# A transformer layer on eight cores: mask additions moved to GpSimd, the start of attention reordered, the residual computed by GpSimd

## The chip, the cores and the metric

The kernel runs on the 8 NeuronCores of one Trainium2 chip. Each core works on one of the 8 batch entries and exchanges nothing with the others. The metric is the device time in microseconds of the slowest core.

## The reference

Four stages are applied to x of 8 x 512 x 512, float32; the change lies wholly in the second. Cut to what matters:

```python
x = rotate(x, theta, phi)                        # pairs of components turned by two angles
emb = silu(sin_emb(timestep)) @ W_ada + b_ada
scale, shift = split(emb)
x = layernorm(x) * (1.0 + scale) + shift
q, k, v = heads(x @ Wq + bq), heads(x @ Wk + bk), heads(x @ Wv + bv)   # 16 heads of 32
scores = q @ k.T / sqrt(32) + attention_bias     # 16 x 512 x 512 per core
scores = where(mask, -inf, scores)
ctx = softmax(scores) @ v
x = x + (ctx @ Wo + bo)
x = x + gelu2((layernorm(x) * g2 + beta2) @ W1 + b1) @ W2 + b2
# then an adapter with a normalization, and a finite-difference step
```

## The kernel before

Products that need precision are made of two parts: a float32 tile is rounded (the "hi" part, ScalarE or VectorE) and the rest is kept (the "lo" part), and hi x hi, hi x lo and lo x hi are summed in PSUM. A projection of q or k for one group of four heads (`project`, L825) is so 12 products of 128x512, and a job of v (`values`, L825 too) as well. In the trace PE is TensorE, DVE VectorE, ACT ScalarE, POOL GpSimd.

The start (up to about 41 us): x is rotated and normalized, turned into columns by TensorE (L954), and scaled. Per tile of 128 of x's 512 features ScalarE writes the hi part `xt[0]` from PSUM (`round_x`, L754); VectorE makes the lo part `xt[1]` in two operations, L535 (PSUM x scale - hi, into `unshifted`, which the trace calls at_rot) and L538 (+ shift). ScalarE then rounds the weights of q (L750), VectorE makes their rest (L541) and casts v's weights (L543), GpSimd makes the rests of k's (L412) and v's weights (L414). TensorE interleaves the first projections of k and q as their operands come, with k in the bank ps_x and q in ps_m, then `round_q`/`round_k` (ACT, L692) and `rest_q`/`rest_k` (DVE, L521) take them to SBUF.

The attention loop runs over 64 units (4 groups of heads x 4 tiles of queries x 4 heads); four units with the same group and tile are a step. Each engine has its own program with a loop over a slot t, and the order in it is written out by hand; what belongs to slot t is given by small functions (`slot_v`, `slot_project`, `slot_taken`, ...). For a step TensorE makes the scores of four heads in four banks (`scores`, L857). The mask is a table of 0 and -1e30 (`masked_add`, bf16). For units in `ON_POOL`, the odd ones from 3 on, GpSimd adds it to the bias tile in SBUF (`masked`, L403); for the others TensorE adds it with one more product, the identity times the table (L863). VectorE then adds scores and bias and takes the row maximum (`bias_and_max`, L563), ScalarE takes the exponential (L709), TensorE turns the tile four slots later (L873), ScalarE or VectorE (L718, L572) copies it out, and TensorE multiplies with v (L889). Between the first two maxima of a step VectorE has two small operations on 128x4 (L589, `join_spoilt`, and L578, `spoil`). The scores of a step wait for all four maxima of the step before.

The bias tiles arrive in a ring of 8 slots, one slot a step: the first eight are issued by the sync engine (SP), the later ones by ScalarE when the step that held the slot has been turned. GpSimd works through its units in their order, ahead of the others.

The residual, scale and shift applied to x in its original order, is made in the first three slots of VectorE's loop, interleaved with the maxima: `scale_residual` (L509, L512) reads the scale and shift rows in the banks ps_p0 and ps_p1, and GpSimd adds bo (L419). The banks are needed for turned tiles, so TensorE's first turns wait for it, as does SP's load of Wo, with three of the bias loads behind it.

W1's four quarters are cast by VectorE (`round_w1`, L603), a tile of 128x512 a slot from slots 14, 30, 43 and 53; their rests are made by GpSimd for the first and the last quarter and by VectorE for the two between (`rest_w1`, L335). The first quarter's rest stands in GpSimd's order ahead of unit 23's mask.

## Time and profile before

| | us |
|---|---|
| median of 3 runs | 303.34 (301.37 to 316.26) |
| profiled execution, slowest core | 302.32 |
| its span from first to last instruction (core 1) | 300.5 |
| spans of the 8 cores | 295.2 to 300.5 |
| TensorE busy | 274.1 (91%) |
| VectorE busy | 219.8 (73%) |
| ScalarE busy | 147.8 (49%) |
| GpSimd busy | 95.2 (32%) |

The profile is of one execution; its times are counted from the span's start. An engine's busy time says little by itself here, as the limits differ by stage: up to about 41 us the start, to about 178 us attention, then the two large products and the adapter. What a row in square brackets shows is the idle time ahead of an instruction and what ended it.

### The profile page before, as it was taken

What the parts mean: (1) busy time and instruction counts of PE and PEld (TensorE: products, weight loads), DVE (VectorE), ACT (ScalarE), POOL (GpSimd) and SP (SyncE); (2) the same over time, 40 slices, a digit from 0 to 9 for tenths busy, and PEclk for the clock granted to TensorE, in tenths of its full rate; (3) what the DMA queues carried; (4) which work ended last, traced back from release to release, by engine and by line L of the source; (5) the groups of instructions that cost most, each with busy time, mean ns of one, the idle gap of its engine ahead of it and who ended that gap; (6) DMA issues with size and microseconds to landing.
All of it is one profiled execution on the core that took longest, in us unless ns stands there. A gap on an engine that the chain in (4) does not pass through costs nothing. (4 is left out here: it accounts for less than half of the span.)

```text
span 300.5 us, 5327 instructions; the slowest of 8 cores (295.2 to 300.5 us)
## 1 busy us (share of the span) xinstructions
PE 274.1 (91%) x1993; PEld 201.7 (67%) x1993; DVE 219.8 (73%) x477; ACT 147.8 (49%) x299; POOL 95.2 (32%) x97
## 2 busy tenths in 40 slices
PE   7995799679897986997999999999999999998994
PEld 7473567457674764654766799888888778786441
DVE  4869549464868797778896971888873898796980
ACT  4578122256866864766888363566662212120212
POOL 1344604970499451200060320000000316254530
PEclk9998799989999997999999999999999999999999
DMA  7999992889778743501303003884408000101104
GB/s 113 372 282 307 290 329 95 264 293 314 231 241 203 205 148 80 202 2 24 119 10 134 0 3 76 270 282 144 138 4 292 22 0 2 36 5 32 38 0 140
DMA packets 20955, 43.16 MB, mean 144 GB/s; under 512 B 1321, under 2 KB 1845, under 8 KB 20802
## 3 DMA queue, kind: packets, MB, share of 16 engines
q1 hardware_dynamic: 16706, 34.43, 36.8%
q10 hardware_dynamic: 4224, 8.39, 9.6%
q8 instruction: 16, 0.26, 0.3%
q14 instruction: 9, 0.07, 0.1%
HBM read 41.74 MB, written 1.05 MB: 142 GB/s over the span
## 5 line engine op out<-in xcount | busy, mean ns | idle before, releaser
L709 ACT ACTIVATE at_probs<-at_probs,at_neg_max 128x512 f32<-128x512 f32 x64 | 46.3, 724 | 22.2 <-DVE at_neg_max L563 22.0
L563 DVE CUSTOM_DVE_ANT_0 at_probs<-shared,at_probs 128x512 f32<-128x512 f32 x48 | 32.8, 682 | 23.1 <-PE shared L863 23.1
L873 PEld LDWEIGHTS at_ps_p<-padded,at_probs 128*128 128x128 f32 x256 | 31.6, 145 | 16.2 <-issue 10.6
L1475 PE MATMUL ff_acc<-weights,ff_act_hi 128*128 128x512 f32 x128 | 42.2, 411 | 0.0
L403 POOL TENSOR_TENSOR at_probs<-at_probs,at_masked_add 128x512 f32<-128x512 f32 x31 | 35.9, 1199 | 19.3 <-DMA at_probs<-in_fside_Bx16xSxS 19.3
L1019 PE MATMUL shared<-h_hi,weights 128*128 128x512 f32 (+1 forms) x152 | 41.2, 357 | 0.3 <-PEq L338 0.3
L873 PE MATMUL at_ps_p<-padded,at_probs 128*128 128x128 f32 x256 | 38.0, 281 | 3.0 <-DVE at_probs_t L572 3.0
L718 ACT COPY at_probs_t<-at_ps_p 128x512 f32<-128x512 f32 x48 | 27.9, 584 | 21.0 <-PE at_ps_p L873 20.8
L1019 PEld LDWEIGHTS shared<-h_hi,weights 128*128 128x128 f32 x152 | 26.9, 188 | 4.6 <-issue 0.5
L825 PE MATMUL at_ps_m<-weights 128*128 128x512 f32 x96 | 29.1, 434 | 0.0
L1475 PEld LDWEIGHTS ff_acc<-weights,ff_act_hi 128*128 128x128 f32 x128 | 23.4, 188 | 6.2 <-issue 1.4
L1019 PE MATMUL shared<-h_lo,weights 128*128 128x512 f32 (+1 forms) x76 | 27.1, 356 | 0.0
L1169 POOL TENSOR_TENSOR x<-x,ff_rows 128x512 f32<-128x512 f32 x4 | 6.3, 1573 | 61.1 <-PE ff_ps_t L1436 61.1
L1475 PE MATMUL ff_acc<-weights,ff_act_lo 128*128 128x512 f32 x64 | 25.3, 395 | 0.0
L335 POOL TENSOR_TENSOR weights<-raw,weights 128x512 fp32r<-128x512 f32 x8 | 10.2, 1280 | 36.6 <-DVE weights L603 36.6
L825 PEld LDWEIGHTS at_ps_m<-weights 128*128 128x128 f32 x96 | 18.2, 204 | 4.2 <-issue 0.8
L1383 ACT ACTIVATE ff_act<-shared,columns 128x512 f32<-128x512 f32 x16 | 11.1, 691 | 19.9 <-PE shared L1019 18.5
L1241 DVE TENSOR_TENSOR ff_act_lo<-ff_act,ff_act_hi 128x512 fp32r<-128x512 f32 x16 | 11.0, 690 | 10.8 <-ACT ff_act_hi L1383 10.7
L825 PE MATMUL at_ps_x<-weights 128*128 128x512 f32 x48 | 13.9, 422 | 4.9 <-DVE weights L538 3.3
L889 PE MATMUL at_ps_x<-at_probs_t,at_v_sb 128*32 128x128 f32 x512 | 17.6, 279 | 0.0
L857 PE MATMUL shared<-at_k_hi,at_q_hi 32*128 32x512 f32 x48 | 8.3, 511 | 9.7 <-DVE at_neg_max L563 9.7
L1019 PEld LDWEIGHTS shared<-h_lo,weights 128*128 128x128 f32 x76 | 14.3, 188 | 2.2
(240 smaller groups left out, 560.6 us busy)
## 6 DMA issues: line engine op xcount, KB each, us to landing
at_probs<-in_fside_Bx16xSxS SPq DMA_DIRECT2D x8, 1024.0 KB, 17.8
at_probs<-in_fside_Bx16xSxS ACTq DMA_DIRECT2D x8, 1024.0 KB, 8.1
raw<-in_L_cond_W SPq DMA_DIRECT2D x6, 1024.0 KB, 6.6
at_w_ada<-in_L_cond_W_ada SPq DMA_DIRECT2D x4, 512.0 KB, 9.5
ff_raw<-in_L_cond_W SPq DMA_DIRECT2D x2, 1024.0 KB, 6.4
x<-in_x SPq DMA_DIRECT2D x2, 512.0 KB, 7.2
at_probs_t<-in_L_cond_Wk SPq DMA_DIRECT2D x1, 1024.0 KB, 13.6
at_ctx_t<-in_L_cond_Wq SPq DMA_DIRECT2D x1, 1024.0 KB, 16.3
```

What stands on the lines that cost most here:

```text
L335: ops.tensor_tensor(shared.slot(q, 1)[:, t, :], raw[:, t, :], shared.slot(q, 0)[:, t, :].bitcast(F32), ALU.subtract).then_inc(shared.w1_sp ...
L403: g_.tensor_tensor(tile, tile, masked_add[:, s % T, :], ALU.add).then_inc(bias_masked, 1)
L563: v.tensor_tensor_reduce(tile, ps_s[head][:, :], tile, -1.0, 3.0e38, ALU.add, ALU.min, neg_max[s % 2][:, head:head + 1]).then_inc(scores_b ...
L709: nc.scalar.activation(tile, tile, ACT.Exp, scale=-1.0, bias=neg_max[s % 2][:, head:head + 1], accum_out=sums[s % 2][:, head:head + 1]).th ...
L718: nc.scalar.copy(probs_t[s % 2][:, head, :, :].rearrange("p t k -> p (t k)"), ps_p[u % 2][:, :]).then_inc(turned_taken[u % 2], 1)
L825: product = nc.tensor.matmul(job_bank(n)[:, :], lhs, rhs, start=(k == 0), stop=(k == len(products) - 1))
L873: last = nc.tensor.transpose(ps_p[u % 2][:, t * P:(t + 1) * P], probs[:, u % RING, t * P:(t + 1) * P], ident[:, :])
L889: last = nc.tensor.matmul(ps_ctx[s % 2][head * DH:(head + 1) * DH, :], v_sb[:, t, col:col + DH], probs_t[s % 2][:, head, t, :], start=(t = ...
L1019: last = nc.tensor.matmul(shared.banks[i % SCORE_BANKS][:, tokens], lhs, rhs, start=(k == 0 and tokens.start == 0), stop=(k == len(pairs) ...
L1241: v.tensor_tensor(acts[1][:, i, :], act32[:, i % 2, :], acts[0][:, i, :].bitcast(F32), ALU.subtract).then_inc(act_split, 1)
L1383: nc.scalar.activation(out, ps_f[i % 3][:, :], ACT.Gelu_apprx_sigmoid, bias=columns[:, COL_B1 + i:COL_B1 + i + 1]).then_inc(gelu_made, 1)
L1475: last = nc.tensor.matmul(acc[n % 2][:, :], lhs, rhs, start=(i == 0 and k == 0), stop=(i == FT - 1 and k == 2))
```

## The change

- **Mask.** `ON_POOL` keeps the odd units from 3 in the first half (15 of them) and has all 32 units of the second half. GpSimd so adds the mask of 47 units where it had 31, and TensorE's mask products of units 32, 34, ..., 62 are gone, 16 in number.
- **x's lower halves.** After each hi part ScalarE makes shift - hi into `unshifted`; VectorE makes the lo part in one operation with the PSUM bank as a source: bank x scale + that.
- **First projections.** TensorE makes all of k's products for the first group, with two small warm-up products after some of them, then all of q's. k's bank is always ps_x and q's ps_m now; warm-up products write into the last score bank.
- **Second projections.** Those of the second group, k ahead of q, both stand behind the first scores (q's stood ahead of them); rounding and rests follow in slot 1.
- **Residual.** ScalarE copies the scale and shift rows from PSUM to `g2` and `beta2`, whose own values are loaded later. GpSimd adds bo to the shift row once, then has a multiplication and an addition per tile, one such operation behind each of its first nine masks. TensorE's first turns wait for the copies alone.
- **Loads.** The bias loads 5 to 7 and the experts' are issued without a wait; Wo's load, and what is behind it on SP, waits for the residual.

```diff
@@ -76,7 +76,7 @@
...
-JOB_X, JOB_Q0, JOB_K0 = 0, T, T + 1
+JOB_X, JOB_FIRST = 0, T
...
@@ -105,7 +105,7 @@
 
     if g == 1:
 
-        return range(which - 1, which)
+        return range(0, 1)
...
@@ -132,15 +132,24 @@
...
-ON_POOL = range(3, UNITS, 2)
+ON_POOL = tuple(range(3, UNITS // 2, 2)) + tuple(range(UNITS // 2, UNITS))
 
 
 def job_q(g):
-    return JOB_QK + 2 * (g - 2) if g >= 2 else JOB_Q0 + 2 * g
+    return JOB_QK + 2 * (g - 2) if g >= 2 else JOB_FIRST + 2 * g + 1
 
 
 def job_k(g):
-    return job_q(g) + 1
+    return JOB_QK + 2 * (g - 2) + 1 if g >= 2 else JOB_FIRST + 2 * g
+
+
+def nth_q(g):
+
+    return T + 2 * g + (1 if g >= 2 else 2)
+
+
+def nth_k(g):
+    return T + 2 * g + (2 if g >= 2 else 1)
 
...
@@ -276,6 +285,8 @@
...
+        scale_kept, shift_kept = g2, beta2
+
...
@@ -317,13 +328,13 @@
...
-            if n < JOB_Q0:
+            if n < JOB_FIRST:
                 return (ps_m, ps_s[2], ps_s[1], ps_s[0])[n]
             if n >= JOB_O[0]:
                 return (ps_m, ps_p[0], ps_m, ps_p[1], ps_s[GH - 1], ps_p[0], ps_m, ps_x)[n - JOB_O[0]]
             if n >= JOB_QK:
                 return ps_m
-            return (ps_m, ps_x, ps_x, ps_m, ps_x, ps_m, ps_x, ps_m)[n - JOB_Q0]
+            return (ps_x, ps_m)[(n - JOB_FIRST) % 2]
...
@@ -367,12 +378,11 @@
...
-                    if s == 4:
-                        sp.wait_ge(residual_scaled, T)
-                        sp.dma_start(wo[:, :, :], by_tiles("L1_cond_Wo")).then_inc(wo_in, 16)
-                    if s == 5:
-                        sp.dma_start(shared.ids[:, :], a["expert_ids"].partition_broadcast(P)).then_inc(shared.expert_in, 16)
-                        sp.dma_start(shared.experts[:, :, :], a["experts_t"]).then_inc(shared.expert_in, 16)
+                sp.dma_start(shared.ids[:, :], a["expert_ids"].partition_broadcast(P)).then_inc(shared.expert_in, 16)
+                sp.dma_start(shared.experts[:, :, :], a["experts_t"]).then_inc(shared.expert_in, 16)
+
+                sp.wait_ge(residual_made, T)
+                sp.dma_start(wo[:, :, :], by_tiles("L1_cond_Wo")).then_inc(wo_in, 16)
...
@@ -412,16 +422,33 @@
...
-                pool.wait_ge(rows_in, 16)
-                for t in range(T):
-
-                    pool.wait_ge(residual_scaled, t + 1)
-                    g_.tensor_tensor(x1[:, t, :], x1[:, t, :], bo, ALU.add).then_inc(residual_made, 1)
+
+                def in_order(row):
+                    return row.rearrange("p (f c) -> p f c", c=4)
+
+                def residual(n):
+
+                    if n == 0:
+                        pool.wait_ge(rows_in, 16)
+                        pool.wait_ge(rows_copied, 2)
+                        g_.tensor_tensor(shift_kept, shift_kept, bo, ALU.add).then_inc(residual_chain, 1)
+                        return
+                    t = (n - 1) // 2
+                    pool.wait_ge(residual_chain, n - t)
+                    if n % 2:
+                        pool.wait_ge(job_taken, JOB_X + DT)
+                        g_.tensor_tensor(in_order(unshifted[:, t, :]), x1[:, t, :].rearrange("p (c f) -> p f c", c=4),
+                                         in_order(scale_kept), ALU.mult).then_inc(residual_chain, 1)
+                    else:
+                        g_.tensor_tensor(x1[:, t, :], unshifted[:, t, :], shift_kept, ALU.add).then_inc(residual_made, 1)
+
                 pool.wait_ge(mask_made, 1)
-                for u in ON_POOL:
+                for n, u in enumerate(ON_POOL):
                     if u == W1_FIRST_REST:
                         rest_w1(pool, nc.gpsimd, 0)
                     masked(u)
+                    if n <= 2 * T:
+                        residual(n)
...
@@ -499,18 +526,6 @@
...
-                def scale_residual(t):
-
-                    if t == 0:
-                        dve.wait_ge(job_taken, JOB_X + DT)
-                    v.tensor_tensor(in_order(unshifted[:, t, :]), x1[:, t, :].rearrange("p (c f) -> p f c", c=4),
-                                    in_order(scale_row[:, :]), ALU.mult).then_inc(residual_chain, 1)
-                    dve.wait_ge(residual_chain, t + 1)
-                    v.tensor_tensor(x1[:, t, :], unshifted[:, t, :], shift_row[:, :], ALU.add).then_inc(residual_scaled, 1)
...
                 take_columns()
                 for t in range(DT):
-                    dve.wait_ge(rounded, t + 1)
-                    v.scalar_tensor_tensor(unshifted[:, t, :], job_bank(JOB_X + t)[:, :], cond_cols[:, t:t + 1],
-                                           xt[0][:, t, :].bitcast(F32), ALU.mult, ALU.subtract).then_inc(unshifted_made, 1)
                     dve.wait_ge(unshifted_made, t + 1)
-                    v.tensor_scalar(xt[1][:, t, :], unshifted[:, t, :], cond_cols[:, DT + t:DT + t + 1], None, ALU.add).then_inc(job_taken, 1)
+                    v.scalar_tensor_tensor(xt[1][:, t, :], job_bank(JOB_X + t)[:, :], cond_cols[:, t:t + 1],
+                                           unshifted[:, t, :], ALU.mult, ALU.add).then_inc(job_taken, 1)
...
                 v.tensor_copy(wv[0], raw_v).then_inc(values_rounded, 1)
+                rest_k(0)
                 rest_q(0)
-                rest_k(0)
...
@@ -637,9 +650,6 @@
...
-                    if t < LAST:
-                        for i in range(t, T if t == LAST - 1 else t + 1):
-                            scale_residual(i)
...
@@ -649,7 +659,10 @@
                         spoil(step)
                     if t % GH == GH - 1 and 0 <= step < STEPS:
                         invert(step)
-                    for g in range(1, GROUPS):
+                    if t == slot_taken(1, 1):
+                        rest_k(1)
+                        rest_q(1)
+                    for g in range(2, GROUPS):
...
@@ -758,15 +771,24 @@
                 act.wait_ge(cond_taken, 2)
                 for t in range(DT):
                     round_x(t)
+                    act.wait_ge(rounded, t + 1)
+                    nc.scalar.activation(unshifted[:, t, :], xt[0][:, t, :].bitcast(F32), ACT.Identity, scale=-1.0,
+                                         bias=cond_cols[:, DT + t:DT + t + 1]).then_inc(unshifted_made, 1)
                 round_weights(raw_in[0], raw_q, wq, DH ** -0.5)
                 act.wait_ge(mask_landed, 16)
                 nc.scalar.activation(masked_add[:, :, :], mask_in[:, :, :], ACT.Identity, scale=MASKED).then_inc(mask_made, 1)
                 nc.scalar.activation(unused[:, :], shared.power[:, :], ACT.Exp)
                 act.wait_ge(chain, 15)
+                round_k(0)
                 round_q(0)
-                round_k(0)
+
+                nc.scalar.copy(scale_kept, scale_row[:, :]).then_inc(rows_copied, 1)
+                nc.scalar.copy(shift_kept, shift_row[:, :]).then_inc(rows_copied, 1)
                 for t in range(UNITS + TAKE):
-                    for g in range(1, GROUPS):
+                    if t == slot_taken(1, 1):
+                        round_k(1)
+                        round_q(1)
+                    for g in range(2, GROUPS):
...
@@ -866,7 +888,7 @@
                 def turn(u):
                     pe.wait_ge(probs_ready, u + 1)
                     if u < 2:
-                        pe.wait_ge(residual_scaled, T)
+                        pe.wait_ge(rows_copied, 2)
...
@@ -928,7 +950,7 @@
                 def keep_warm(count):
 
                     for _ in range(count):
-                        nc.tensor.matmul(ps_ctx[0], ident[:, :], ident[:, :], start=True, stop=True)
+                        nc.tensor.matmul(ps_s[GH - 1][:, 0:P], ident[:, :], ident[:, :], start=True, stop=True)
...
@@ -955,18 +977,33 @@
...
-                for which, landed in ((1, KEYS_ROUNDED), (0, QUERIES_ROUNDED)):
-                    pe.wait_ge(weights_rounded, landed)
-                    for t in range(DT):
-                        pe.wait_ge(rounded, t + 1)
-                        project(which, 0, t, t + 1)
-                    for t in range(DT):
-                        pe.wait_ge(job_taken, JOB_X + t + 1)
-                        project(which, 0, DT + t, DT + t + 1)
-                for which in range(2):
-                    pe.wait_ge((queries_split, keys_split)[which], 1)
-                    project(which, 0, 2 * DT)
-                for t in range(-1, slot_o(LAST) + 1):
+
+                def first_products(w):
+                    return [[(w[i][:, t, 0:P], xt[j][:, t, :]) for t in range(DT)] for i, j in HI_LO]
+
+                high, low_x, low_w = first_products(wk)
+                keys = high + low_x[:2] + low_w + low_x[2:]
+                pe.wait_ge(weights_rounded, KEYS_ROUNDED)
+                for t in range(DT):
+                    pe.wait_ge(rounded, t + 1)
+                    job(job_k(0), keys, t, t + 1)
+                    keep_warm(KEEP_WARM)
+                for t in range(2):
+                    pe.wait_ge(job_taken, JOB_X + t + 1)
+                    job(job_k(0), keys, DT + t, DT + t + 1)
+                    keep_warm(KEEP_WARM)
+                pe.wait_ge(keys_split, 1)
+                job(job_k(0), keys, DT + 2, 2 * DT + 2)
+                for t in range(2, DT):
+                    pe.wait_ge(job_taken, JOB_X + t + 1)
+                    job(job_k(0), keys, 2 * DT + t, 2 * DT + t + 1)
+                    keep_warm(KEEP_WARM)
+                queries = sum(first_products(wq), [])
+                pe.wait_ge(weights_rounded, QUERIES_ROUNDED)
+                job(job_q(0), queries, 0, 2 * DT)
+                pe.wait_ge(queries_split, 1)
+                job(job_q(0), queries, 2 * DT)
+                for t in range(slot_o(LAST) + 1):
...
@@ -982,7 +1019,10 @@
                         for j in range(T):
                             if 0 <= t - slot_oa(stage, j) < len(OUTPUT_GROUPS[stage]):
                                 output_a(stage, j, t - slot_oa(stage, j))
-                    for g in range(1, GROUPS):
+                    if t == slot_project(1, 1)[0]:
+                        project(1, 1)
+                        project(0, 1)
+                    for g in range(2, GROUPS):
```

TensorE before, from the warm-up products at the end of the turns of x to the second step's first scores. at_ps_x takes k's first products and at_ps_m q's:

```order
L931 MATMUL at_ps_x<-padded 128x128 x12
L825 MATMUL at_ps_x<-weights 128x512 x8
L825 MATMUL at_ps_m<-weights 128x512 x12
L825 MATMUL at_ps_x<-weights 128x512 x16
L857 MATMUL shared<-at_k_hi,at_q_hi 128x512 x3
L863 MATMUL shared<-at_masked_add,at_ident_bf 128x512 x3
L825 MATMUL at_ps_m<-weights 128x512 x12
L825 MATMUL at_ps_x<-weights 128x512 x12
L825 MATMUL at_ps_m<-weights 128x512 x12
L825 MATMUL at_ps_x<-weights 128x512 x12
L857 MATMUL shared<-at_k_hi,at_q_hi 128x512 x3
```

The third row is q's first projection, and the fourth holds the end of k's (4) and all of q's second (12), ahead of the first scores.

TensorE after, the same stretch:

```order
L953 MATMUL at_ps_s<-padded 128x128 x12
L847 MATMUL at_ps_x<-weights 128x512
L953 MATMUL at_ps_s<-padded 128x128 x2
L847 MATMUL at_ps_x<-weights 128x512
...
L847 MATMUL at_ps_x<-weights 128x512 x5
...
L847 MATMUL at_ps_m<-weights 128x512 x12
L879 MATMUL shared<-at_k_hi,at_q_hi 128x512 x3
...
L885 MATMUL shared<-at_masked_add,at_ident_bf 128x512 x3
L847 MATMUL at_ps_x<-weights 128x512 x12
L847 MATMUL at_ps_m<-weights 128x512 x12
L847 MATMUL at_ps_x<-weights 128x512 x12
L847 MATMUL at_ps_m<-weights 128x512 x12
L847 MATMUL at_ps_x<-weights 128x512 x12
L879 MATMUL shared<-at_k_hi,at_q_hi 128x512 x3
```

k's products (at_ps_x) now come first, with warm-up products between, q's twelve (at_ps_m) follow, and the scores come right behind; behind the mask products of the first step stand five jobs of twelve (k, q, three of v) where there were four.

GpSimd before, from the rests of k's and v's weights to the end of its masks in the loop; at_rows in the third row is bo:

```order
L412 TENSOR_TENSOR weights<-at_probs_t,weights 128x2048
L414 TENSOR_TENSOR weights<-at_probs_t,weights 128x2048
L419 TENSOR_TENSOR x<-x,at_rows 128x512 x4
L403 TENSOR_TENSOR at_probs<-at_probs,at_masked_add 128x512 x10
L335 TENSOR_TENSOR weights<-raw,weights 128x512 x4
L403 TENSOR_TENSOR at_probs<-at_probs,at_masked_add 128x512 x21
L335 TENSOR_TENSOR weights<-raw,weights 128x512 x4
```

GpSimd after; at_rows is here the kept scale or shift, and at_rot is `unshifted`:

```order
L422 TENSOR_TENSOR weights<-at_probs_t,weights 128x2048
L424 TENSOR_TENSOR weights<-at_probs_t,weights 128x2048
L413 TENSOR_TENSOR at_probs<-at_probs,at_masked_add 128x512
L434 TENSOR_TENSOR at_rows<-at_rows 128x512
L413 TENSOR_TENSOR at_probs<-at_probs,at_masked_add 128x512
L440 TENSOR_TENSOR at_rot<-x,at_rows 128x512
L413 TENSOR_TENSOR at_probs<-at_probs,at_masked_add 128x512
L443 TENSOR_TENSOR x<-at_rot,at_rows 128x512
...
L413 TENSOR_TENSOR at_probs<-at_probs,at_masked_add 128x512
L346 TENSOR_TENSOR weights<-raw,weights 128x512 x4
L413 TENSOR_TENSOR at_probs<-at_probs,at_masked_add 128x512 x37
L346 TENSOR_TENSOR weights<-raw,weights 128x512 x4
```

The first mask now comes ahead of the residual, whose nine operations alternate with the first ten masks; the masks behind the first L335 group rise from 21 to 37.

## Rows read from the trace of the kernel before

**Rows 1.** The page, part 2: TensorE's busy tenths in 40 equal slices of the span
```profile
PE   7995799679897986997999999999999999998994
```
**Rows 2.** Timeline of TensorE, 30 to 57: start us, us, operation, [idle before <-releaser]
```profile
30.17 4.80 PE L825 MATMUL at_ps_m<-weights 128*128 128x512 f32 x12
...
37.44 3.06 PE L825 MATMUL at_ps_x<-weights 128*128 128x512 f32 x12 [1.56 <-DVE at_k_lo L521]
40.42 0.50 PE L857 MATMUL shared<-at_k_hi,at_q_hi 32*128 32x512 f32 x3
...
50.76 2.88 PE L825 MATMUL at_ps_x<-weights 128*128 128x512 f32 x12
56.21 0.50 PE L857 MATMUL shared<-at_k_hi,at_q_hi 32*128 32x512 f32 x3 [2.57 <-DVE at_neg_max L563]
```
**Rows 3.** Timeline of VectorE, 22 to 37
```profile
22.62 3.35 DVE L538 TENSOR_SCALAR weights<-at_rot,at_cond_cols 128x512 fp32r<-128x512 f32 x1
...
29.04 0.49 DVE L538 TENSOR_SCALAR weights<-at_rot,at_cond_cols 128x512 fp32r<-128x512 f32 x1
29.44 2.28 DVE L541 SCALAR_TENSOR_TENSOR weights<-at_ctx_t,weights 128x2048 fp32r<-128x2048 f32 x1
...
36.63 0.75 DVE L521 SCALAR_TENSOR_TENSOR at_k_lo<-at_ps_x,columns,at_k_hi 128x512 fp32r<-128x512 f32 x1
```
**Rows 4.** Timeline of ScalarE, 20 to 26
```profile
20.98 0.76 ACT L754 ACTIVATE weights<-at_ps_m,at_cond_cols 128x512 fp32r<-128x512 f32 x1
...
23.63 1.91 ACT L750 ACTIVATE weights<-at_ctx_t 128x2048 fp32r<-128x2048 f32 x1
```
**Rows 5.** Timeline of GpSimd, 21 to 109
```profile
21.15 4.55 POOL L412 TENSOR_TENSOR weights<-at_probs_t,weights 128x2048 fp32r<-128x2048 f32 x1 [3.34 <-ACT weights L750]
32.94 4.56 POOL L414 TENSOR_TENSOR weights<-at_probs_t,weights 128x2048 fp32r<-128x2048 f32 x1 [7.25 <-DVE weights L543]
...
54.16 11.22 POOL L403 TENSOR_TENSOR at_probs<-at_probs,at_masked_add 128x512 f32<-128x512 f32 x10
78.06 1.28 POOL L335 TENSOR_TENSOR weights<-raw,weights 128x512 fp32r<-128x512 f32 x1 [12.68 <-DVE weights L603]
...
84.38 14.61 POOL L403 TENSOR_TENSOR at_probs<-at_probs,at_masked_add 128x512 f32<-128x512 f32 x13
...
106.19 2.74 POOL L403 TENSOR_TENSOR at_probs<-at_probs,at_masked_add 128x512 f32<-128x512 f32 x2 [3.71 <-DMA at_probs<-in_fside_Bx16xSxS]
```
**Rows 6.** Groups by line of VectorE: busy us, mean ns of one, idle before them
```profile
L563 DVE CUSTOM_DVE_ANT_0 at_probs<-shared,at_probs 128x512 f32<-128x512 f32 x48 | 32.8, 682 | 23.1 <-PE shared L863 23.1
...
L603 DVE CAST weights<-raw 128x512 fp32r<-128x512 f32 x16 | 10.2, 641 | 0.0
...
L578 DVE TENSOR_SCALAR at_spoilt<-at_neg_max 128x4 f32<-128x4 f32 x16 | 6.0, 376 | 0.0
```
**Rows 7.** Lines L603 and L578: ns min/median/max, first and last start us
```profile
L603 DVE CAST weights<-raw x16: 412/420/1385, 77.6 to 154.4; 128x512 fp32r<-128x512 f32 x16
...
L578 DVE TENSOR_SCALAR at_spoilt<-at_neg_max x16: 155/163/1206, 58.2 to 163.3; 128x4 f32<-128x4 f32 x16
```
**Rows 8.** Timeline of VectorE at 106
```profile
106.28 1.62 DVE L335 TENSOR_TENSOR weights<-raw,weights 128x512 fp32r<-128x512 f32 x1
```
**Rows 9.** Timeline of TensorE: first rows of steps 8 and 9, mask products of step 15
```profile
106.25 0.50 PE L857 MATMUL shared<-at_k_hi,at_q_hi 32*128 32x512 f32 x3 [1.01 <-DVE at_neg_max L563]
...
116.29 0.80 PE L857 MATMUL shared<-at_k_hi,at_q_hi 32*128 32x512 f32 x3 [2.55 <-DVE at_neg_max L563]
...
158.39 0.60 PE L863 MATMUL shared<-at_masked_add,at_ident_bf 128*128 128x512 bf16 x2
158.83 1.04 PE L873 MATMUL at_ps_p<-padded,at_probs 128*128 128x128 f32 x8
```
**Rows 10.** Windows: us, then busy us of each engine, granted clock, DMA share, GB/s
```profile
30.00:41.00 11.00, 9.44 (x40) 6.96 (x40) 4.37 (x4) 1.85 (x3) 4.56 (x1) 0.81 0.99 300
...
65.00:73.00 8.00, 8.00 (x83) 6.03 (x79) 3.63 (x13) 5.09 (x14) 0.38 (x1) 0.79 1.03 333
```

10 lines of the change are left out of this document (4 added, 6 removed).

## The prediction

> **What bounds the kernel now.** I read the page's strip of busy tenths first [rows 1], a slice being 7.5 us. TensorE (PE) stands at 9 in nearly every slice from the twentieth on, so through the end of attention (about 178 us) and all that follows it is the bound, and after attention the change edits nothing: whatever reaches that point earlier or later reaches the end by as much. The thin places are slices 4 and 5 (the first projections), 8 and 9 (the first steps of attention), and single slices up to the nineteenth. Those stretches I then read in order of time, engine by engine.
>
> In the start, TensorE's rows [rows 2] show three things. The twelve products at 30.17 take 4.80 us, where the twelve of a values job at 50.76 take 2.88. The projection of q for the second group (37.44, 3.06 us) stands ahead of the first scores (40.42), though no unit of the first sixteen uses it. And TensorE idles 2.57 us before the second step's scores (56.21), waiting for VectorE (DVE). VectorE's rows [rows 3] give one cause of the late start: of the four operations L538 that write x's lower halves the first takes 3.35 us and the last 0.49. ScalarE (ACT) has done its rounding by 23.6 [rows 4], so that wait isn't its. GpSimd's rows [rows 5] lay the reason beside it: its 128x2048 subtraction runs from 21.15 to 25.70, and the slow L538 ends at 25.97, just behind it.
>
> The same pair meets again in the loop. VectorE's cast L603 has a mean of 641 ns over 16 [rows 6] where its shortest is 412; the 128x4 operation L578 has a mean of 376 where its shortest is 155 [rows 7]. The casts lose (641 - 420) x 16 = 3.5 us, L578 (376 - 163) x 16 = 3.4 us against their medians, and single ones of L335 run to 1.62 [rows 8]. All of it falls where GpSimd adds masks. Operations of VectorE that read PSUM don't show it: L563 has a mean of 682 over 48 [rows 6], those beside GpSimd's 13 masks in a row (84.38, 14.61 us [rows 5]) among them.
>
> Last, the pace of the loop: step 8 begins at 106.25 and step 9 at 116.29 [rows 9], 10.0 us with TensorE idle for 2.55 at its end; it is the step in which VectorE splits W1's second quarter.
>
> **The start.** Before, x's lower halves are done at 29.53 (29.04 + 0.49). Now ScalarE makes shift minus x's rounded half: per tile a rounding (0.76) and a second operation of the same shape from SBUF, taken at the same price, which waits for the first: about 1.5 us a tile from 20.98, the last at 27.1. VectorE then needs one operation with a PSUM source (0.75, as L521 [rows 3]) for each: the last at 28.0. ScalarE's q weights move from 25.5 to 27.1 + 1.91 = 29.0; VectorE splits them in 2.28 [rows 3]: 31.4. Casting wv and GpSimd's second subtraction (32.94 [rows 5]) keep their place. TensorE does all of k first (needs 28.0, done about 29.5), then q: eight products from 29.1, at 2.88/12 = 0.24 each 1.9 us, and four behind 31.4: 32.6. Rounding (0.7), rest (0.75) and hand-overs (0.1 each) follow: the first scores at 34.7. At the slow rate of 4.80/12 = 0.40 the queries end near 35.2 and scores begin at 37.3. Before, with a granted clock of 0.81 over 30 to 41 [rows 10], the rate was the slow one, after TensorE had waited for the lower halves; this wait shrinks and warm-up products stand between the k products, so I take a value near the fast end, 35.3.
>
> From the first scores to the second's TensorE had 13.22 us of work (40.42 to 50.76 + 2.88) and 2.57 of waiting. The work gains the one projection moved behind the scores, 2.95: 16.2 us. Does VectorE keep up? It loses eight residual operations; four maxima (0.68), two rests (0.75) and three additions to v of the same size are 6.3 us in 16; each values job waits for a bank two jobs back. GpSimd's first mask is now ahead of the residual: 37.5 + 1.1, against 54.16. So the wait goes, and nothing is late next: scores of step 1 at 35.3 + 16.2 = 51.5 against 56.21, **-4.7** (bounds: 34.7 gives -5.3, 37.3 gives -2.7). The two copies of rows on ScalarE (at most 0.76 each, as a rounding from PSUM) start with the rest of q on VectorE and end while the first scores are made.
>
> In 65 to 73 the granted clock is 0.79 with TensorE busy throughout [rows 10], a mean between its two levels of 2.4 and 1.2 GHz; the 2.57 us of idleness came before. At full clock the stretch would save 0.21 x 8 = 1.7. I take half, **-0.8** (0 to -1.7).
>
> **The residual on GpSimd.** One addition, four multiplications and four additions stand alone among the first nine masks, nine operations where four were. An addition costs what L335 costs, 1.28 [rows 5]. A multiplication with a strided source is not in the trace on this engine; its bounds are a mask's 1.12 and the whole 4.55 of L412, which is four times the size. I take 1.3, by the nearest row. From 37.5: ten masks at 1.12, five additions and four multiplications end at 60; with 4.55 each, at 73. GpSimd's next work, L335, waited 12.68 us and began at 78.06 [rows 5], some 73.4 now. So it costs nothing at either end. Wo's load, which waits for it now, is used from unit 37 on (past 110 us), and loads 5 to 7 of the bias are no longer behind the residual. Loads of W1 behind it wait for L335 anyway.
>
> **The mask of the second half.** Sixteen mask products leave TensorE. A pair takes 0.44 (158.39 to 158.83 [rows 9]), so 8 x 0.44 = 3.5 us where TensorE binds; where VectorE binds, its first unit starts some 0.33 earlier; in step 8, which VectorE binds throughout, nothing. I take **-2.8** (-2.0 to -3.5).
>
> GpSimd gets sixteen masks more. Does it stay ahead? Slots 8 to 11 had landed by the time it reached them, for its 13 masks from 84.38 end with unit 47 and show no wait; four masks take 4.5 us, less than a step. From 73.4 come four L335 (6.4, as before), five masks (5.6) and the four of slot 8: done near 90, 11 us before unit 32 wants it. So no unit waits for GpSimd. But it is then busy without a gap from about 80 to beyond 122, where before it ran 13 masks and then bursts of two (106.19 [rows 5]). Every VectorE operation from SBUF to SBUF in that time waits.
>
> The Trainium skill ("SBUF — State Buffer", section "SBUF: two separate sides") has the rule for it: VectorE in a two-port mode or with two SBUF inputs, and GpSimd, take a shared pair of ports as an exclusive lock for the whole instruction, so the later one stands still. By that rule the new form of x's lower halves escapes, which the 0.75 above has already, while both operations between a step's first two maxima (L589, L578), the casts and L335 are all exposed, each to up to one mask.
>
> By rows: in the burst at 106.19 an L335 took 1.62, twice what any 128x512 operation of VectorE takes unblocked [rows 3, 8], and the longest cast has 1.385 for 0.412. So an operation that follows a blocked one pays about 0.97, and the first of a group half a mask, 0.56. In units 30 to 34 stand eight casts and rests and one pair, in groups of 1, 2, 4, 2, 1: 1.1 + 3.1 + 3.5 = 7.7 us, against two groups of two in the two bursts before, about 3.1; step 8 had hardly any slack, so I put +4.1 of the 4.6 on the path. Step 7's pair and cast add 1.0, also before an idle wait of TensorE. Steps 9 to 11 add three pairs and a few casts, 3 to 5 us of VectorE, most in its waits for scores; I pass on 0.7. Together **+5.8**. Bounds: 0, if TensorE's new slack takes all; above, that price of 3.1 us for the four masks of two bursts on each of sixteen, 12.4, and a little for the residual, 13.
>
> **The sum** is made against the profiled execution, 302.32 us (span 300.5 and 1.8 around it), which is 1.0 under the median of three, 303.34: 302.3 - 4.7 - 0.8 - 2.8 + 5.8 = 299.8. Against the median that is 1.2% less.
>
> **The rivals.**
> A, the stalls are hidden. For: VectorE waited 23.1 us for scores over the loop [rows 6], and the residual has left it. Against: step 8 had no such wait. With +0.6 for the stalls and -3.2 for the masks: 302.3 - 4.7 - 0.8 - 3.2 + 0.6 = 294.2. Chance 0.27.
> B, slower: GpSimd's unbroken masks hold VectorE up wherever it works in SBUF. Place: steps 5 to 11; price: about 13 us on the path (the upper bound). It decides as soon as the stalls on the path exceed 8.3 us, the three gains together. 302.3 - 4.7 - 0.8 - 2.0 + 13 = 307.8. For: 10.0 us in step 8 after four masks. Against: steps without casts have waits for scores in which a pair disappears. Chance 0.10.
> C, the start doesn't come earlier: q's products run at the slow rate and ScalarE's doubled work sets the order; -2.0 there and no clock gain: 302.3 - 2.0 - 2.8 + 5.8 = 303.3. For: a granted clock of 0.8 in this stretch today, and ScalarE on the path. Chance 0.13.
> My forecast has 0.50.
>
> **How the numbers follow.** A measurement of this kernel can tell about 2% from no change, 6.1 us: below 297.3 is faster, above 309.4 slower. A lies mostly below the first (0.23 of its 0.27) and the low flank of the forecast adds 0.06; above the second lies only B's upper part, 0.04. That is 0.29, 0.67 and 0.04. The range is 293.5 to 306.0: down to A, and up past C, with most of B and the sum of all the good ends (291.8) left out.
>
> **What would show it.** Right: x's lower halves in four operations of 0.75 with the last near 28; first scores at 35, second step's near 51.5 with no wait; no bf16 products after unit 31; GpSimd unbroken from 80 to beyond 120; means of L578's and L603's successors well above 376 and 641 ns; step 8 at 12 us or more. Wrong: first scores after 37 (C); step 8 under 9 us with those means high (A); a maximum waiting for a mask of GpSimd, which I exclude; steps 9 to 11 longer than before (B); or residual multiplications above 4.55 us.

## The result

The changed kernel takes 315.91 us (median of 4 runs, 314.84 to 320.54), the kernel before 302.93 beside it (301.37 to 316.26). The ratio is 1.0438, with a 95% interval of 1.0381 to 1.0495: slower, where the prediction had 299.8 and a range up to 306.0. In a program on eight cores the cores of one die are slow in some executions whatever the kernel; the ratios leave such executions out, and where too few others exist (e2, e3, e7, e8 and e12 to e14 below) single times, or spans of the cores that are not slow, stand in place of a median.

The profiled execution of the changed kernel has a span of 314.5 us on its slowest core. Its page, part 2, answers to [rows 1]; a slice is 7.9 us:

```profile
PE   7899799389879308899799999999999799999994
...
PEclk9999999969999955999999999999999999999999
```

TensorE's row has one deep hole, 3 and 0 in slices 14 and 15 (102 to 118 us), with the granted clock at 5 in its second half and just behind it. A second, shallower one is the 3 in slice 8 (55 to 63). Neither stands in [rows 1].

The start is close to the forecast. TensorE, 31 to 52, against [rows 2]:

```profile
31.91 3.01 PE L847 MATMUL at_ps_m<-weights 128*128 128x512 f32 x12
36.58 0.51 PE L879 MATMUL shared<-at_k_hi,at_q_hi 32*128 32x512 f32 x3 [1.66 <-DVE at_q_lo L536]
...
51.89 0.50 PE L879 MATMUL shared<-at_k_hi,at_q_hi 32*128 32x512 f32 x3
```

The second step's scores begin at 51.89, where they began at 56.21 and had waited 2.57. The last operation that makes one of x's lower halves, and the window from 30 to 41 with its granted clock (1.00, 0.81 in [rows 10]):

```profile
28.33 0.75 DVE L550 SCALAR_TENSOR_TENSOR weights<-shared,at_cond_cols,at_rot 128x512 fp32r<-128x512 f32 x1 [0.67 <-ACT at_rot L775]
```

```profile
30.00:41.00 11.00, 9.34 (x54) 7.15 (x53) 6.24 (x8) 6.43 (x10) 7.36 (x4) 1.00 0.97 292
```

Then comes VectorE, 53 to 118, against [rows 7] (L591 was L578, L602 was L589):

```profile
53.83 7.91 DVE L591 TENSOR_SCALAR at_spoilt<-at_neg_max 128x4 f32<-128x4 f32 x1
61.65 0.68 DVE L565 TENSOR_TENSOR at_v_sb<-at_ps_m,at_rows 128x512 f32<-128x512 f32 x1
...
89.11 0.86 DVE L602 TENSOR_TENSOR at_recip<-at_recip,at_spoilt 128x4 f32<-128x4 f32 x1
89.90 1.21 DVE L591 TENSOR_SCALAR at_spoilt<-at_neg_max 128x4 f32<-128x4 f32 x1
...
102.89 14.95 DVE L602 TENSOR_TENSOR at_recip<-at_recip,at_spoilt 128x4 f32<-128x4 f32 x1
117.76 0.16 DVE L591 TENSOR_SCALAR at_spoilt<-at_neg_max 128x4 f32<-128x4 f32 x1
```

Two operations of 128x4, whose usual length is 0.16 us, take 7.91 and 14.95 us. GpSimd in the same time, against [rows 5]:

```profile
38.15 1.17 POOL L413 TENSOR_TENSOR at_probs<-at_probs,at_masked_add 128x512 f32<-128x512 f32 x1
39.28 1.29 POOL L434 TENSOR_TENSOR at_rows<-at_rows 128x512 f32<-128x512 f32 x1
...
41.66 1.57 POOL L440 TENSOR_TENSOR at_rot<-x,at_rows 128x512 f32<-128x512 f32 x1
...
60.56 1.15 POOL L413 TENSOR_TENSOR at_probs<-at_probs,at_masked_add 128x512 f32<-128x512 f32 x1
...
85.42 32.39 POOL L413 TENSOR_TENSOR at_probs<-at_probs,at_masked_add 128x512 f32<-128x512 f32 x29
```

Residual and first masks run from 38.15 to 60.56 + 1.15 = 61.71 without a pause (and without one behind the 128x2048 subtraction L424, which began at 33.64); the first long operation of VectorE ends at 53.83 + 7.91 = 61.74. The 29 masks end at 85.42 + 32.39 = 117.81; the second ends at 102.89 + 14.95 = 117.84. So each ends with GpSimd's whole unbroken run, and not with the mask under way. Yet L602 at 89.11 and L591 at 89.90 were over after about one mask or less, during the same run. Below, a "run" of GpSimd is such an unbroken row of operations; a VectorE operation is "held" when it stands still beside it, and "let in" when it goes on. TensorE pays for both long ones:

```profile
63.68 1.09 PE L895 MATMUL at_ps_p<-padded,at_probs 128*128 128x128 f32 x4 [6.23 <-DVE at_probs_t L585]
...
117.89 0.66 PE L919 MATMUL at_ps_x<-padded,at_recip 128*32 128x128 f32 x8 [12.86 <-DVE at_recip L602]
```

I call the first block 1 and the second block 2. They are no accident of one core: on all eight L591 takes 7.9 to 8.4 us there, and L602 15.0 to 16.0. The windows, against [rows 10], give the granted clock around them, the last figure but two: 0.75 in 65 to 73, in which TensorE is busy throughout, just after the idle 6.23 us.

```profile
65.00:73.00 8.00, 8.00 (x78) 5.88 (x79) 3.63 (x13) 4.75 (x13) 0.00 (x0) 0.75 0.86 212
100.00:140.00 40.00, 25.30 (x249) 17.52 (x248) 34.96 (x59) 18.35 (x45) 23.42 (x21) 0.79 0.31 94
```

VectorE's groups by line, against [rows 6], show where a mean misleads:

```profile
L576 DVE CUSTOM_DVE_ANT_0 at_probs<-shared,at_probs 128x512 f32<-128x512 f32 x48 | 32.7, 683 | 17.3 <-PE shared L885 13.9 <-PE shared L879 3.4
L602 DVE TENSOR_TENSOR at_recip<-at_recip,at_spoilt 128x4 f32<-128x4 f32 x16 | 19.5, 1220 | 0.0
L591 DVE TENSOR_SCALAR at_spoilt<-at_neg_max 128x4 f32<-128x4 f32 x16 | 12.4, 776 | 0.0
L616 DVE CAST weights<-raw 128x512 fp32r<-128x512 f32 x16 | 9.8, 614 | 0.0
```

The casts, which carried most of my estimate, have a mean of 614 ns (641 before); the maxima, which read PSUM, are untouched at 683. Two executions out of 32 of the smallest operations are the long ones.

How the loss grows is seen at the first score product of each step, which the timelines of TensorE give. After, block 2 lies in step 7:

```profile
100.94 0.51 PE L879 MATMUL shared<-at_k_hi,at_q_hi 32*128 32x512 f32 x3
...
121.48 0.80 PE L879 MATMUL shared<-at_k_hi,at_q_hi 32*128 32x512 f32 x3 [1.03 <-DVE at_neg_max L576]
...
131.84 0.50 PE L879 MATMUL shared<-at_k_hi,at_q_hi 32*128 32x512 f32 x3 [0.81 <-DVE at_neg_max L576]
```

| scores of step | before, core 1 | after, core 5 | difference |
|---|---|---|---|
| 0 | 40.42 | 36.58 | -3.8 |
| 1 | 56.21 | 51.89 | -4.3 |
| 2 (behind block 1) | 64.12 | 64.81 | +0.7 |
| 7 | 99.90 | 100.94 | +1.0 |
| 8 (behind block 2) | 106.25 | 121.48 | +15.2 |
| 9 | 116.29 | 131.84 | +15.5 |
| end of the span | 300.5 | 314.5 | +14.0 |

Looked at again, the kernel before had such a long wait too, on one core of eight. Its core 5, VectorE at 94:

```profile
94.10 3.85 DVE L589 TENSOR_TENSOR at_recip<-at_recip,at_spoilt 128x4 f32<-128x4 f32 x1
```

and GpSimd of that core, whose 13 masks end at 83.34 + 14.58 = 97.92, as this operation does (97.95):

```profile
83.34 14.58 POOL L403 TENSOR_TENSOR at_probs<-at_probs,at_masked_add 128x512 f32<-128x512 f32 x13
```

### The profile page after: what moved, and what is told of

The parts are those of the page before. It is cut to its first block and busy times, and to the rows that moved or that the text cites. A ratio compares the mean times of both kernels' runs of the same rounds, so it can differ in the third digit from the quotient of the medians.

```text
span 314.5 us, 5378 instructions; the slowest of 8 cores (309.6 to 314.5 us)
## 1 busy us (share of the span) xinstructions
PE 274.2 (87%) x2009; PEld 204.7 (65%) x2009; DVE 229.7 (73%) x465; ACT 152.1 (48%) x305; POOL 120.5 (38%) x118
## 5 line engine op out<-in xcount | busy, mean ns | idle before, releaser
L413 POOL TENSOR_TENSOR at_probs<-at_probs,at_masked_add 128x512 f32<-128x512 f32 x47 | 54.3, 1184 | 19.5 <-DMA at_probs<-in_fside_Bx16xSxS 19.5
L895 PE MATMUL at_ps_p<-padded,at_probs 128*128 128x128 f32 x256 | 40.5, 292 | 8.4 <-DVE at_probs_t L585 8.4
L1059 PE MATMUL shared<-h_hi,weights 128*128 128x512 f32 (+1 forms) x152 | 41.2, 357 | 0.3 <-PEq L349 0.3
L847 PE MATMUL at_ps_m<-weights 128*128 128x512 f32 x96 | 27.6, 416 | 0.0
L346 POOL TENSOR_TENSOR weights<-raw,weights 128x512 fp32r<-128x512 f32 x8 | 10.3, 1283 | 35.3 <-DVE weights L616 35.3
L602 DVE TENSOR_TENSOR at_recip<-at_recip,at_spoilt 128x4 f32<-128x4 f32 x16 | 19.5, 1220 | 0.0
L847 PEld LDWEIGHTS at_ps_m<-weights 128*128 128x128 f32 x96 | 17.1, 193 | 3.3 <-issue 0.8
L919 PE MATMUL at_ps_x<-padded,at_recip 128*32 128x128 f32 x128 | 6.7, 282 | 12.9 <-DVE at_recip L602 12.9
L953 PE MATMUL at_ps_s<-padded 128*128 128x128 f32 x102 | 16.4, 314 | 1.6 <-POOL eps L399 1.6
L953 PEld LDWEIGHTS at_ps_s<-padded 128*128 128x128 f32 x102 | 15.9, 229 | 2.4 <-POOL eps L399 1.6
```

What stands on the lines that cost most here:

```text
L413: g_.tensor_tensor(tile, tile, masked_add[:, s % T, :], ALU.add).then_inc(bias_masked, 1)
L602: v.tensor_tensor(recip[s % 2][:, :], recip[s % 2][:, :], spoilt[s % 2][:, :], ALU.add).then_inc(recip_ready, 1)
L847: product = nc.tensor.matmul(job_bank(n)[:, :], lhs, rhs, start=(k == 0), stop=(k == len(products) - 1))
L895: last = nc.tensor.transpose(ps_p[u % 2][:, t * P:(t + 1) * P], probs[:, u % RING, t * P:(t + 1) * P], ident[:, :])
L953: nc.tensor.matmul(ps_s[GH - 1][:, 0:P], ident[:, :], ident[:, :], start=True, stop=True)
L1059: last = nc.tensor.matmul(shared.banks[i % SCORE_BANKS][:, tokens], lhs, rhs, start=(k == 0 and tokens.start == 0), stop=(k == len(pairs) ...
```

## The experiments

The theory: while GpSimd's operations follow each other without a pause, a VectorE operation with its operands in SBUF can be held until the pause. Its rivals: each wait is for one mask and the loss is the sum of many; it is the count of masks; it is the particular operation. A "gap" below is made by letting GpSimd wait for the signal of its own previous operation before the next. It leaves GpSimd idle for about 0.08 us and makes a mask come about every 1.25 us (e3) instead of every 1.12.

**Which part of the change: e1 and e2.** e1 is the changed kernel with the old mask units, e2 the kernel before with the new ones.

```diff
-ON_POOL = tuple(range(3, UNITS // 2, 2)) + tuple(range(UNITS // 2, UNITS))
+ON_POOL = range(3, UNITS, 2)
```

(e2 is the same line the other way round, in the kernel before.)

> The changed kernel with the old set of masked units (31, odd ones only); everything else of the change stays. Theory 1 (a VectorE operation from SBUF waits until GpSimd's unbroken run of operations ends, once the run is long): the run of masks behind the first quarter of W1 is 13 or so again, so the block of 15 us on L602 goes, and the block of 7.9 us on L591, which lies in the run of masks and residual, stays. Time 315.9 - 15 + some 3.5 for the 16 mask products = about 303 to 305. Theory 2 (each mask costs VectorE the same small wait, wherever it stands): 16 masks of 47 gone take a third of the loss of 13 us: about 311. Theory 3 (the slowdown is the doubled work at the start or the residual): stays at 314 or more.

> The kernel before with the new set of masked units alone (47). Theory 1: GpSimd's run behind the first quarter of W1 has 29 masks, and a VectorE operation that comes after its twelfth is held to the run's end, 10 to 16 us; the early run (10 masks) holds nothing long. Time 303 + 12 to 16 - 3.5 = 311 to 316. Theory 2: 16 masks more at about 0.3 us of wait each, less 3.5: 303 to 305. Theory 3: 300 to 303.

e1: 302.82 us, ratio 1.0019 (0.9982 to 1.0056). Block 2 is gone (one core has a wait of 3.85 us there, as one core had before), but block 1 stays at 7.9 us on all eight cores, and TensorE's idle time with it, as its row shows:

```profile
62.84 1.09 PE L895 MATMUL at_ps_p<-padded,at_probs 128*128 128x128 f32 x4 [6.25 <-DVE at_probs_t L585]
```

So the old masks give back 315.91 - 302.82 = 13.1 us, near the 12.9 for which TensorE waits in block 2. e2 has a block of 13.4 to 15.3 us on seven cores. Five of these have spans of 309.0 to 311.4 us, where the kernel before has 295.2 to 300.5, as theory 1 expected. Core 7 let the same operation in, and its span is 301.5 us. Core 0 and core 7, at the same place:

```profile
101.19 14.98 DVE L589 TENSOR_TENSOR at_recip<-at_recip,at_spoilt 128x4 f32<-128x4 f32 x1
```

```profile
101.96 0.46 DVE L589 TENSOR_TENSOR at_recip<-at_recip,at_spoilt 128x4 f32<-128x4 f32 x1
```

One program, one execution, two outcomes. The masks alone make block 2, and the rest of the change, with the residual among its masks, makes block 1.

**A gap before every GpSimd operation: e3.** The arithmetic and the order stay the same.

```diff
+                    if 0 < n <= 2 * T + 1 and n % 1 == 0:
+                        if n % 2 == 0 or n == 1:
+                            pool.wait_ge(residual_chain, n // 2 + 1)
+                        else:
+                            pool.wait_ge(residual_made, (n - 1) // 2)
+                    elif n and n % 1 == 0:
+                        pool.wait_ge(bias_masked, n)
                     masked(u)
                     if n <= 2 * T:
+                        if n % 1 == 0:
+                            pool.wait_ge(bias_masked, n + 1)
                         residual(n)
```

(`n % 1 == 0` holds for every n.)

> The changed kernel in which each mask and each residual operation of GpSimd first waits for the signal of the one before it, so that between any two of them the engine is idle for about 0.1 us; the work is the same. Theory 1 in the form that GpSimd keeps the port as long as its next operation is ready: no wait of VectorE is longer than about 1.5 us, both long blocks go, 23 us of blocks become some 10 us of short ones, and the time falls to 294 to 300. Rival (the block depends on how much GpSimd does without a real pause, not on the hand-over from one operation to the next): the run is as long as before, the blocks stay at 8 and 15 us, and the time is 315 to 318.

It takes 297.38 and 298.01 us, 18 us below the changed kernel. No VectorE operation beside a mask or the residual takes over 1.7 us on any core, although GpSimd is as busy as in the changed kernel (122.8 us on the slowest core, 120.5 there). The groups of L611 (the join, L602) and L600 (L591), against 1220 and 776 ns:

```profile
L611 DVE TENSOR_TENSOR at_recip<-at_recip,at_spoilt 128x4 f32<-128x4 f32 x16 | 5.6, 353 | 0.0
...
L600 DVE TENSOR_SCALAR at_spoilt<-at_neg_max 128x4 f32<-128x4 f32 x16 | 4.2, 263 | 0.0
```

So it is the pause that releases VectorE, and not a smaller load on GpSimd.

**Fewer gaps: e4, e5, e6.** A gap at every fourth, eighth and sixteenth mask: e3 with `n % 4`, `n % 8` and `n % 16` in place of `n % 1`.

> The changed kernel in which only every fourth of GpSimd's masks (and the residual operation behind it) waits for the operation before. Theory 1: a block ends at the next such gap, so none is longer than about 5 us (four masks) in the long run and about 9 in the first one, where residual operations lie between; time between that of the kernel with all waits and 315.9, about 297 to 303. Rival (as above): 315 to 318.

> The changed kernel with a gap in GpSimd's order at every eighth mask only (and at the residual operation behind the first). Runs without a gap are eight masks long in the loop and some 15 operations in the residual's stretch. Theory 1a (a run of GpSimd lets VectorE in between two operations up to about its eleventh, then not until the run ends): in the long stretch no wait over 1.7 us; in the residual's stretch a block of up to 3 us may stand, as its operations 12 to 15 lie before the gap. Time near that with a gap at every fourth, 298 to 300. Theory 1b (a run lets VectorE in only by chance): some waits of 3 to 9 us, time 300 to 306.

> As before with a gap at every sixteenth mask. Theory 1a: VectorE's first operation from SBUF that comes after about the eleventh of a run waits for the run's end, at most some 5 us in the long stretch, and in the residual's stretch the block of 7.9 us is back nearly whole, as the gap at the sixteenth mask comes after it; time 302 to 308. Rival (the block has nothing to do with gaps and only with the number of masks): as the changed kernel, 314 to 317.

e4: ratio 0.9897 (0.983 to 0.9964), no such operation over 1.7 us. e5: 0.9985 (0.9947 to 1.0023), and block 1 is back on all cores at 4.6 to 4.7 us, cut short by the gap but longer than the 3 us that theory 1a allowed. e6: 1.0206 (1.0137 to 1.0275), with block 1 at 8.0 to 8.1 us on all cores, and 5.7 us in the long stretch on one. L600 (L591) on core 0 of e5, then of e6:

```profile
51.87 4.64 DVE L600 TENSOR_SCALAR at_spoilt<-at_neg_max 128x4 f32<-128x4 f32 x1
```

```profile
51.92 8.09 DVE L600 TENSOR_SCALAR at_spoilt<-at_neg_max 128x4 f32<-128x4 f32 x1
```

The operation starts at the same time in both. It is held for what is left of the run: the operation under way and three more of 15 in e5, six more of 18 in e6. This is the plainest evidence that the end of the run lets it in.

**The gaps with the old masks: e7.** e3 with the one line of e1.

> The changed kernel with a gap before each of GpSimd's operations and the old 31 masked units. Compared with the kernel with all gaps and 47 masks (about 297.7) it gives the net worth of the 16 masks without long blocks: 3.5 us of mask products come back, and the short waits in steps 6 to 10 shrink by what I had put at 5.8 us. If both were sized rightly the time is 295.5; if the short waits are hidden, 299 to 301.

Four executions take 294.58 to 297.38 us, ratio 0.9813 (0.975 to 0.9876): about 1.9% below the kernel before, with the interval wholly below 1. It has the start and the residual of the change, without block 1. The spans of its eight cores are 287.2 to 292.7 us.

**Without the small operations: e8.** Spoil and join are left out, that is the term which they add to the reciprocals of the sums; `invert` signals `recip_ready` itself.

```diff
-                    if t % GH == 0 and 1 <= step <= STEPS:
-                        join_spoilt(step - 1)
-                    if t % GH == 0 and 0 <= step < STEPS:
-                        spoil(step)
```

> The changed kernel without VectorE's two 128x4 operations per step (spoil and join, which spread a non-finite maximum; they are left out). Theory 1 (any VectorE operation with its operands in SBUF is held, those with a PSUM source never): the block of 7.9 us goes, since no other operation from SBUF lies in that run, and the block of 15 us moves to the next one, the cast of W1 in unit 30, some 2 to 3 us later, so 12 to 13 us; time 303 to 307. Rival (the small operations themselves are at fault): both blocks go, 293 to 298.

Block 1 is gone, and the time is 305.25 us in a single execution. Block 2 moved to a cast, on all eight cores, 13.7 to 13.8 us. VectorE of core 0, and GpSimd's run, which ends at 110.85; the cast ends at 111.13, and its own 0.41 us are in that:

```profile
97.37 13.76 DVE L616 CAST weights<-raw 128x512 fp32r<-128x512 f32 x1
```

```profile
78.43 32.42 POOL L413 TENSOR_TENSOR at_probs<-at_probs,at_masked_add 128x512 f32<-128x512 f32 x29
```

It isn't one form: a cast is held as the join was. But not every operation from SBUF to SBUF is. The reciprocal of 128x4 (L598 after), once a step, was never held: 2048 executions over all traces, 812 of them begun beside a working GpSimd, took 156 to 178 ns.

**Asking often: e9 and e12.** Theory 1b was that a VectorE that often has an operation which could be held (that "asks" often) is let in each time. e9 adds a 128x1 operation behind each maximum, e12 one of 128x4, outputs unread.

```diff
+                    if t < UNITS:
+                        v.tensor_scalar(probe[:, t:t + 1], step_x[:, 0:1], 40.0, None, ALU.mult)
```

and in e12:

```diff
+                    if t < UNITS:
+                        v.tensor_scalar(probe[:, 4 * (t % 8):4 * (t % 8) + 4], cond_cols[:, 0:4], 40.0, None, ALU.mult)
```

> The changed kernel with one more VectorE operation on 128x1, from SBUF to SBUF, behind each of the 64 maxima. GpSimd's order has no gap. Theory 1b (what shuts VectorE out is a long run of GpSimd in which VectorE has not asked for about five operations): VectorE now asks every 1 to 2 us, so it is let in each time, the blocks of 7.9 and 15 us go, and each request in a run costs up to one mask, some 0.6 to 1.05 us: 35 requests beside masks, 25 us of VectorE, time 305 to 325 without any wait over 2 us. Theory 1a (after about the eleventh operation of a run nothing is let in until it ends, whatever went before): a block of 8 us or more stands in each long run, at the first request behind its eleventh operation, and the second is longer than 15 us; time 320 or more.

> The changed kernel with one more VectorE operation in each of the 64 units: a tensor_scalar of 128x4 from SBUF to SBUF, the form of the operation that stood still for 7.9 us (the 128x1 one of the run before never took more than 0.154 us, so it never had to wait and its run said nothing on this). Nobody reads its output. Theory 1b, a GpSimd that is asked often for its turn keeps giving it: every one of these waits for at most one mask (up to 1.3 us), no wait over 1.7 us remains, and the time falls under 310 in spite of some 45 waits of 0.6 us on VectorE. Rival, being asked often changes nothing and from about the 11th operation of an unbroken GpSimd run on any such operation may be held to its end: one of the new operations or of the old ones stands still for 6 to 9 us in the residual stretch and for 13 to 22 us in the 29 masks, now possibly earlier since there are more candidates, and the time is 316 to 325. Rival, the wait comes earlier still: a new operation right behind the run's start is held for all of its 32 us, time over 325.

e9: ratio 1.0533 (1.0474 to 1.0591), and both blocks stay, 5.6 to 6.9 and 13.2 to 15.8 us. I first took this for the fall of theory 1b. It was an error of mine: the 128x1 operations had a minimum, median and maximum of 141, 148 and 154 ns on core 1, right in front of the 15.82 us of the join. This form is never held, so e9 doesn't ask more often.

```profile
101.60 0.15 DVE L655 TENSOR_SCALAR at_probe<-at_step_x 128x1 f32<-128x1 f32 x1
101.67 15.82 DVE L603 TENSOR_TENSOR at_recip<-at_recip,at_spoilt 128x4 f32<-128x4 f32 x1
```

The 128x4 form does wait. In e12 the long run of masks holds nothing on any core: some 20 short waits each, no operation over 1.5 us. In the residual stretch one added operation is held on six cores for 9.4 to 11.3 us, and on the other two for 2.4. Spans are 305.1 to 311.6 us (309.6 to 314.5 in the changed kernel). So theory 1b came out in the long run of masks, and not in the sparser stretch, which is what e13 and e14 were for.

**Asking more often, or once a step: e13 and e14.** e13 adds such operations behind `rest_k(1)`, `rest_q(1)` and each `take_v` too; e14 has one per step alone.

```diff
                         rest_k(1)
+                        asked = asked + 1; v.tensor_scalar(probe[:, 4 * (asked % 16):4 * (asked % 16) + 4], cond_cols[:, 0:4], 40.0, None, ALU.mult)
                         rest_q(1)
+                        asked = asked + 1; v.tensor_scalar(probe[:, 4 * (asked % 16):4 * (asked % 16) + 4], cond_cols[:, 0:4], 40.0, None, ALU.mult)
...
                         take_v(t - slot_v(0))
+                        asked = asked + 1; v.tensor_scalar(probe[:, 4 * (asked % 16):4 * (asked % 16) + 4], cond_cols[:, 0:4], 40.0, None, ALU.mult)
```

e14, against e12:

```diff
-                    if t < UNITS:
+                    if t < UNITS and t % GH == 2:
```

> The run before, with further such 128x4 operations behind the rests of the second k and q and behind each addition to v, so that in the residual stretch too VectorE asks at least every 3 us. Over the traces so far, an operation asking less than 5 us after VectorE last had its turn was let in 374 times and held 4 times, at 5 to 6 us 62 and 25 times, above 8 us 0 and 50 times. Theory 2, the time since VectorE's last turn decides: no operation on any core waits over 1.7 us, neither in the residual stretch nor in the 29 masks, and the undisturbed cores have spans of 303 to 308 us (the added operations cost VectorE some 30 us of waits of up to 1.1 us). Rival, the residual stretch has a reason of its own (its mixture of lengths, or the 128x2048 subtraction at its head): six or more cores again have one operation held for 9 to 12 us there.

> The changed kernel with one added 128x4 operation per step, behind its third maximum: 16 in all, so that in the loop the interval between VectorE's turns is at most some 4 us where it was 5.08 from the pair to the next join. Theory 2, the time since the last turn decides: none of the 29 masks' stretch holds an operation (block 2 gone on all eight cores), the first block stays (its interval from 33.6 to 53.8 us is cut only to some 6 to 10, held 7 us or more), the time near 304, as with the old masks. Rival, it is the distance into GpSimd's unbroken run: block 2 stays, 12 to 17 us, at the 14th to 18th operation, and the time is 314 to 318.

e13: the long run holds nothing again. In the residual stretch three cores hold an operation for 7.4 to 11.7 us and five have none over 1.9; neither expectation (none; six or more) came out. e14: block 1 as expected, 7.9 to 8.1 us on all cores. Block 2 is gone on three cores and there on five, 12.5 to 15.6 us, so neither of its expectations came out whole. Cores 3 and 0 show that no rule of mine decides it. On both the run begins with the last L347, and the join comes 19.57 and 19.58 us into it and 2.6 us after the end of VectorE's last operation of a form that waits, the added one:

```profile
103.88 0.76 DVE L603 TENSOR_TENSOR at_recip<-at_recip,at_spoilt 128x4 f32<-128x4 f32 x1
```

```profile
103.26 14.09 DVE L603 TENSOR_TENSOR at_recip<-at_recip,at_spoilt 128x4 f32<-128x4 f32 x1
```

Core 3 has a span of 304.9 us and core 0 one of 310.4. Single executions took 318.98 us (e13) and 318.22 (e14).

**Gaps elsewhere: e10 and e11.** e10 is the kernel before with a gap before each mask, e11 is e4 with the old masks.

```diff
+                    if n:
+                        pool.wait_ge(bias_masked, n)
                     masked(u)
```

> The kernel before with a gap before each of GpSimd's masks and nothing else. One core of eight showed a block of 3.8 us in the run of 13 there; the gaps take it away, and the others lose nothing: 301 to 303, no difference that can be measured. This says how much of the gain over the kernel before is due to the gaps alone. Rival: the short waits shrink too, 297 to 300.

> The changed kernel with the old 31 masked units and a gap at every fourth mask. Runs of four to seven operations let VectorE in; so it should be as fast as the one with a gap before each operation, 295 to 298, as GpSimd is not what ends there.

e10: ratio 0.9976 (0.9939 to 1.0012): gaps by themselves gain next to nothing, so most of e7's gain is the change's. e11: 0.9852 (0.9818 to 0.9885), 299.98 us beside 304.8. Against the expectation six cores still have an operation held for 2.3 to 3.6 us in the residual stretch, in a run of only 7, as on core 3:

```profile
53.66 3.60 DVE L600 TENSOR_SCALAR at_spoilt<-at_neg_max 128x4 f32<-128x4 f32 x1
```

**All runs together.** Over the traces of these 16 kernels and all their cores I took each VectorE operation that ran at least 0.04 us above its form's shortest and began during a GpSimd run of more than one operation. 105 took over 1.6 us more. Of these, 104 were let in 0.12 to 0.13 us ahead of the end of GpSimd's run (their own end less their form's shortest length). The other one, in e13, waited 1.7 us.

Of the attention's operations among them 1157 had at least two GpSimd operations still to come. Those among a run's first ten were let in 685 times and held twice, the later ones let in 373 times and held 97. For these it matters how long VectorE had been away. When its last operation of a form that waits had ended under 5 us ago, 317 were let in and 13 held; at 5 us and more, 56 and 84.

## Why the prediction was wrong

**The start** went by the forecast's mechanism, and its size came out in part by luck. x's lower halves come in four operations of 0.75 on VectorE, the last at 28.33 + 0.75 = 29.1 (forecast 28.0). The first scores were late, 36.58 against 35.3: q's twelve products began only at 31.91, behind the last of k's, and I had eight of them done by 31.0. They ran at the fast rate, 3.01 us for twelve, with a granted clock of 1.00. From their end to the scores I had put 2.1 us, more than the terms named there add up to; it took 1.7. Then TensorE needed 51.89 - 36.58 = 15.3 us to the second step's scores where I had 16.2, and that gave most of the delay back: 51.89 against 51.5, with no wait, -4.3 where I had -4.7. With the clock term that is -5.5 forecast. e7, which has the start and the residual and no block, measures (1 - 0.9813) x 302.9 = 5.7, some 0.7 of it perhaps by the gaps (e10).

**The clock** term rests on one core. On core 1, which I had read, the low window was 65 to 73. On core 5 of the same execution it was 57 to 65 (0.84), and 65 to 73 was at full clock with TensorE as busy:

```profile
65.00:73.00 8.00, 8.00 (x96) 5.71 (x89) 3.85 (x14) 5.66 (x15) 0.00 (x0) 1.00 1.01 345
```

Each of the eight cores had 0.79 to 0.85 in one of these two windows or both. In e7 five cores have 1.00 in both, and three still have 0.79, now in 57 to 65, the slowest among them:

```profile
57.00:65.00 8.00, 6.29 (x46) 4.29 (x48) 4.87 (x16) 3.99 (x10) 7.53 (x7) 0.79 0.80 283
65.00:73.00 8.00, 8.00 (x110) 6.08 (x106) 4.20 (x14) 5.72 (x16) 0.07 (x1) 1.00 0.90 238
```

In the changed kernel, with block 1, all eight are low in both, 0.62 to 0.88 and 0.69 to 0.89. So the -0.8 did not come there, and whether the start alone would bring it is not settled.

**The residual on GpSimd, "it costs nothing at either end", is the first step that failed.** Its own sizes were fair: multiplications 1.55 us for 1.3, the end at 61.7 for 60. But I checked only that GpSimd would be done in time, not what an unbroken 23 us of it does to VectorE beside it. I gave this stretch "a little" in a bound; it costs block 1, for which TensorE waits 6.2 us. From step 1 to step 2 the changed kernel needs 12.9 to 13.4 us on its eight cores, e7 7.9. e1, which has this block alone, prices it against e7: (1.0019 - 0.9813) x 302.9 = 6.2 us.

**The stalls under the masks, +5.8, are the step that decided.** I worked from "an operation that follows a blocked one pays about 0.97, and the first of a group half a mask": every wait ends at the end of the mask under way. That holds for most of them, as 89.11 and 89.90 above show. For two of 32 small operations the wait ended with the run. The price was 12.9 us of TensorE's time in one place, and my upper bound of 13 us for everything was built from many small waits.

Those small waits were not far from what I put, as e3 shows, which has the masks and no block. Its step 8 takes 11.5 us on all eight cores, where e7, with the old masks, takes 7.4 to 10.0:

```profile
102.98 0.50 PE L888 MATMUL shared<-at_k_hi,at_q_hi 32*128 32x512 f32 x3 [1.96 <-DVE at_neg_max L585]
...
114.44 0.80 PE L888 MATMUL shared<-at_k_hi,at_q_hi 32*128 32x512 f32 x3 [3.63 <-DVE at_neg_max L585]
```

e3's two times (297.7 in the middle) against the four of e7 (295.5) make the 16 masks without a block a loss of some 2 us, where I had -2.8 + 5.8 = +3.0. In the changed kernel itself step 8 took 10.4 us and not 12 or more: GpSimd's run had ended at 117.8, with block 2 and ahead of that step, and only four masks fell beside it (from 126.59). They had also begun late. The rests of W1, which I had from 73.4 on, began at 79.10, behind block 1; in e3 at 74.62.

The Trainium skill ("SBUF — State Buffer", section "SBUF: two separate sides") calls the shared pair of ports an exclusive lock that whoever starts first has for the whole instruction. As to who is touched the trace agrees: maxima, with one input in PSUM, took 683 ns beside GpSimd, while in the changed kernel a 128x4 tensor_scalar took up to 8.4 us and a two-input join up to 16.0. As to how long, it doesn't, and the measurement decides: 14.95 us is no single instruction of GpSimd's but the rest of the mask under way and the 13 behind it, at 1.12 each.

**The rivals.** B, slower, named the right engines and the place of block 2 (steps 5 to 11), but not block 1's, by the wrong route and too low (307.8 against 315.9), and I gave it 0.10. What should have raised it was in the trace of before: one core of eight had an operation of 3.85 us at the eleventh place of a run of fourteen. I had read the slowest core alone, whose longest join or spoil took 1.21 us. The change doubled that run and made a second one.

**The sum, as measured,** by the table of steps, from core 1 before to core 5 after: 300.5 - 4.3 (start) + 5.0 (block 1) + 0.3 (to step 7) + 14.2 (step 7, with block 2) + 0.3 (step 8) - 1.5 (all behind it) = 314.5. The last term holds the mask products that are gone: from step 9 to step 15 it is 41.2 us before and 38.7 after, -2.5 where I had -2.8.

**Open** is what decides in the single case. The place in the run and the time since VectorE's last operation of a form that waits shift the odds and don't settle it (e14's two cores). Why the residual stretch holds earlier than the masks, with e11's run of 7, was not found either.

## What to carry to other kernels

Before giving an idle GpSimd a long row of work, look how long it runs without a pause, and which VectorE operations with SBUF on both sides fall into it: the price isn't one instruction but can be the rest of the run. A wait of GpSimd for its own previous signal before each operation cost nothing measurable here (e10) and took 18 us back (e3). At every fourth mask it did nearly as well, though waits of up to 3.6 us came through in e11. Leaving out the two small VectorE operations of a step moved the longer block to a cast (e8). And read the longest execution of a form, and a window's clock, on every core, not on one.

## What the runs showed of the hardware

- A VectorE operation of 128x4, 0.16 us long, took up to 16.0 us beside GpSimd's unbroken run, and 104 of 105 operations held for over 1.6 us were let in 0.12 to 0.13 us ahead of its end.
- A gap of 0.08 us in that run, at a wait of GpSimd for its own signal, ended the hold (e5: 4.6 us, e6: 8.1, for the same operation at the same time).
- The same program in the same execution held it on some cores and not on others (e2: seven and one; e14: five and three).
- A 128x1 tensor_scalar from SBUF to SBUF never waited (e9, 512 executions on eight cores, 137 to 154 ns), nor did a 128x4 reciprocal (2048 executions, 156 to 178 ns); the 128x4 tensor_scalar did.
- GpSimd's multiplication with a strided source took 1.50 to 1.57 us against 1.25 to 1.35 for an addition of the same size in order; how much of that is the stride, no run here separates.
